# Feed-forward stage: one bank per group of inner columns, biases in one pass, the output by tile

### What is the reference?

```python
x = x + cross_attention(layernorm(x), ctx)
x = x + linear_attention(layernorm(x))
src = layernorm(x)
src = _ln(src + _moe_attn(src, ...), ln1_g, ln1_b)     # called y below
src2 = jax.nn.relu(src @ W1 + b1) @ W2 + b2
x = x + _ln(src + src2, ln2_g, ln2_b)
```

### Which lines change?

The feed-forward gets eight banks: four for the inner columns, two for the turned tiles (one per chunk of 128 features) and two for the output (one per token tile). All biases are added by four matmuls of 512 columns and two of 256, ahead of the turn of `y`; the first four multiply the parts of `b1` by marks (ones and zeros) that ScalarE makes in the expert stage. `hidden` runs for all groups, then `contract` for tile 0 and tile 1. Rounding and splitting of `y` go by chunk. The normalization uses two fused operations per tile in place of three plain ones, and the second one goes by tile. The last split of weights on VectorE moves from the end of the expert stage into the feed-forward. The warming transposes are 8 at the end of the expert stage and 6 and 10 in the feed-forward, in place of 38.

```diff
-WARM_TURNS_START, WARM_TURNS_X, WARM_TURNS_QK, WARM_TURNS_ATT = 9, (9, 3), 6, (16, 12)
+WARM_TURNS_START, WARM_TURNS_X, WARM_TURNS_QK, WARM_TURNS_ATT, WARM_TURNS_END = 9, (9, 3), 6, (16, 12), 8
...
+        def make_marks(act):
+
+            for half, rows in enumerate((slice(0, P // 2), slice(P // 2, P))):
+                for j in range(2):
+                    ins = nc.scalar.activation(g.ff_marks[rows, j], g.ones[rows, :].unsqueeze(1).to_broadcast([P // 2, OWN, P]), ACT.Copy, scale=1.0 if j == half else 0.0)
+            ins.then_inc(g.ff_marks_ready, 1)
...
+                        make_marks(act)
...
-            split_ff(dve, nc.vector, 3)
...
+            pe.wait_ge(o_split, LAST)
+            keep_warm(nc, g, gbank, WARM_TURNS_END)
...
-WARM_TURNS_FF = 38
+WARM_TURNS_FF = 6, 10
...
-        turn, outbank = bank("ff_turn"), bank("ff_outbank")
-        hbank = [bank(f"ff_hbank{i}") for i in range(2)]
...
+        turn, outbank = [bank(f"ff_turn{c}") for c in range(CH)], [bank(f"ff_outbank{t}") for t in range(OWN)]
+        hbank = [bank(f"ff_hbank{i}") for i in range(GROUPS_OF_CHUNKS)]
...
+            pool.wait_ge(y_rounded, CH)
...
-            act.wait_ge(y_turned, 1)
-            nc.scalar.activation(y_hi[:, :, :], turn[:, :], ACT.Copy).then_inc(y_rounded, 1)
+            for c in range(CH):
+                act.wait_ge(y_turned, c + 1)
+                nc.scalar.activation(y_hi[:, c], turn[c][:, 0:OWN * P], ACT.Copy).then_inc(y_rounded, 1)
             for k in range(GROUPS_OF_CHUNKS):
                 act.wait_ge(h_ready, k + 1)
-                if k >= 2:
-                    act.wait_ge(out_ready, k - 1)
-                nc.scalar.activation(h_hi[:, k % 2], hbank[k % 2][:, :], ACT.Relu).then_inc(h_rounded, 1)
-            find_root(1)
+                nc.scalar.activation(h_hi[:, k], hbank[k][:, :], ACT.Relu).then_inc(h_rounded, 1)
+            for t in range(OWN):
+                find_root(1 + t)
...
+            def centre(i, rows, gains):
+
+                k, tiles = NORMS[i]
+                for t in each(tiles):
+                    nc.vector.scalar_tensor_tensor(centred[:, k, t], rows[:, t], mean_var[:, k, t, 0:1], gains, ALU.subtract, ALU.mult).then_inc(centred_ready, 1)
...
+            def scale(i, added, to, done):
+                k, tiles = NORMS[i]
+                for t in each(tiles):
+                    dve.wait_ge(centred_ready, OWN * k + t + 1)
+                    nc.vector.scalar_tensor_tensor(to[:, t], centred[:, k, t], rstd[:, k, t:t + 1], added[t], ALU.mult, ALU.add).then_inc(done, 1)
...
-            gain(0, ln1_g, [ln1_b] * OWN, y, y_ready)
...
+            centre(0, g.src, ln1_g)
+            invert_root(0)
+            scale(0, [ln1_b] * OWN, y, y_ready)
+            for c in range(CH):
+                dve.wait_ge(y_rounded, c + 1)
+                nc.vector.tensor_tensor(y_lo[:, c], turn[c][:, 0:OWN * P], y_hi[:, c].bitcast(F32), ALU.subtract).then_inc(y_split, 1)
+            dve.wait_ge(g.ff_w_rounded, QHEADS)
+            nc.vector.tensor_tensor(g.ff_halves[1][3], g.wv_raw[:, 3], g.ff_halves[0][3].bitcast(F32), ALU.subtract).then_inc(g.ff_w_split[3], 1)
...
-            dve.wait_ge(out_ready, GROUPS_OF_CHUNKS)
             dve.wait_ge(y_ready, OWN)
-            nc.vector.tensor_tensor(res[:, :, :], outbank[:, :].rearrange("p (t d) -> p t d", t=OWN), y[:, :, :], ALU.add).then_inc(res_ready, 1)
-            dve.wait_ge(res_ready, 1)
-            normalize(1, res)
             dve.wait_ge(x_ready, 1)
-            gain(1, ln2_g, [x_biased[:, t] for t in range(OWN)], result, result_ready)
+            for t in range(OWN):
+                dve.wait_ge(out_ready, t + 1)
+                nc.vector.tensor_tensor(res[:, t], outbank[t][:, 0:DIM], y[:, t], ALU.add).then_inc(res_ready, 1)
+                dve.wait_ge(res_ready, t + 1)
+                find_deviation(1 + t, res)
+                centre(1 + t, res, ln2_g)
+                invert_root(1 + t)
+                scale(1 + t, [x_biased[:, t] for t in range(OWN)], result, result_ready)
 
...
+            def add_biases():
+
+                pe.wait_ge(g.ff_marks_ready, 1)
+                pe.wait_ge(g.ff_biases_split, 3)
+                for k in range(GROUPS_OF_CHUNKS):
+                    nc.tensor.matmul(hbank[k][:, :], g.ff_b1_parts[:, k * P:(k + 1) * P], marks[:, :, :, :].rearrange("p j t n -> p (j t n)"),
+                                     start=True, stop=False)
+                for t in range(OWN):
+                    nc.tensor.matmul(outbank[t][:, 0:DIM], marks[0:64, 0, 0], g.ff_b2_parts[:, t * DIM:(t + 1) * DIM], start=True, stop=False)
+
             def hidden(k):
-
-                if k >= 2:
-                    pe.wait_ge(h_split, k - 1)
                 for j in range(2):
                     f = slice((2 * k + j) * P, (2 * k + j + 1) * P)
-                    to = hbank[k % 2][:, j * OWN * P:(j + 1) * OWN * P]
-                    nc.tensor.matmul(to, g.ff_b1_parts[:, f], ones[:, :], start=True, stop=False)
+                    to = hbank[k][:, j * OWN * P:(j + 1) * OWN * P]
                     for d in range(CH):
-                        for w, part in ((g.ff_w1_hi, y_hi), (g.ff_w1_hi, y_lo), (g.ff_w1_lo, y_hi)):
-                            ins = nc.tensor.matmul(to, w[:, d, f], part[:, d], start=False, stop=(d == CH - 1 and w is g.ff_w1_lo))
+                        for w, part in ((g.ff_w1_hi, y_hi), (g.ff_w1_lo, y_hi), (g.ff_w1_hi, y_lo)):
+                            if k + j == 0:
+                                pe.wait_ge(y_split if part is y_lo else y_rounded, d + 1)
+                            ins = nc.tensor.matmul(to, w[:, d, f], part[:, d], start=False, stop=(j == 1 and d == CH - 1 and part is y_lo))
                 ins.then_inc(h_ready, 1)
 
...
+            def contract(t):
+                tokens = slice(t * P, (t + 1) * P)
+                for k in range(GROUPS_OF_CHUNKS):
+                    pe.wait_ge(h_split, k + 1)
+                    if k % 2 == 0:
+                        pe.wait_ge(g.ff_w_split[CH + k // 2], 1)
                     for c in range(2):
                         f = 2 * k + c
                         for part, w in ((h_hi, g.ff_w2_hi), (h_hi, g.ff_w2_lo), (h_lo, g.ff_w2_hi)):
-                            ins = nc.tensor.matmul(to, part[:, k % 2, c, tokens], w[:, f], start=False,
-                                                   stop=(t == OWN - 1 and f == FC - 1 and part is h_lo))
+                            ins = nc.tensor.matmul(outbank[t][:, 0:DIM], part[:, k, c, tokens], w[:, f], start=False, stop=(f == FC - 1 and part is h_lo))
                 ins.then_inc(out_ready, 1)
 
-            keep_warm(nc, g, outbank, WARM_TURNS_FF)
+            keep_warm(nc, g, turn[0], WARM_TURNS_FF[0])
+            add_biases()
+            keep_warm(nc, g, turn[0], WARM_TURNS_FF[1])
             for t in range(OWN):
                 pe.wait_ge(y_ready, t + 1)
                 for c in range(CH):
-                    ins = nc.tensor.transpose(turn[:, (OWN * c + t) * P:(OWN * c + t + 1) * P], y[:, t, c * P:(c + 1) * P], g.ident[:, :])
-            ins.then_inc(y_turned, 1)
-            pe.wait_ge(ones_ready, 1)
-            pe.wait_ge(y_split, 1)
+                    ins = nc.tensor.transpose(turn[c][:, t * P:(t + 1) * P], y[:, t, c * P:(c + 1) * P], g.ident[:, :])
+                    if t == OWN - 1:
+                        ins.then_inc(y_turned, 1)
             for half in range(CH):
                 pe.wait_ge(g.ff_w_split[half], 1)
-            pe.wait_ge(g.ff_biases_split, 2)
-            hidden(0)
             for k in range(GROUPS_OF_CHUNKS):
-                if k + 1 < GROUPS_OF_CHUNKS:
-                    hidden(k + 1)
-                contract(k)
+                hidden(k)
+            for t in range(OWN):
+                contract(t)
...
+        self.ff_marks, self.ff_marks_ready = sb("ff_marks", [P, 2, OWN, P], F32R), self.sem("ff_marks_ready")
...
+        self.ff_b1_raw = sb("ff_b1_raw", [P, FFN // 2])[:, :]
...
+        self.ff_b1_parts = self.wqk_hi[:, 0].rearrange("p s f -> p (s f)")
...
+    to["ff_b1"], to["ff_b2"] = ff["b1"].reshape(FC // 2, 2, P).transpose(1, 0, 2).reshape(2, FFN // 2), ff["b2"].reshape(1, DIM)
```

More of the change, by code:

```diff
@@ L1465, in round_ff_biases @@
         def round_ff_biases(act):
-            act.wait_ge(g.ff_biases_loaded, 16 * (2 + 2 * OWN))
+            act.wait_ge(g.ff_biases_loaded, 16 * (4 + 2 * OWN))
             act.wait_ge(wqk_split, QUARTERS)
@@ L1470, in round_ff_biases @@
             nc.scalar.activation(g.ff_b2_parts, g.ff_b2_raw, ACT.Copy).then_inc(g.ff_biases_rounded, 1)
+        def make_marks(act):
[3 more added lines that the diff above has]
+            ins.then_inc(g.ff_marks_ready, 1)
         def split_ff_biases(dve):
-            row = slice(32, 33)
-            for k, (parts, raw) in enumerate(((g.ff_b1_parts, g.ff_b1_raw), (g.ff_b2_parts, g.ff_b2_raw))):
```

(102 more changed lines are left out.)

### What does the profiler show before the change?

One profiled execution on the slowest core, in us unless ns is written; L12 is line 12 of the kernel. 1 busy time (PEld: TensorE's weight loads), 2 busy tenths in 40 slices (PEclk: granted clock), 3 DMA queues, 4 the chain that ended last, 5 costly groups with the idle time before them and its releaser, 6 DMA issues. The chain is left out here.

```text
span 695.5 us, 23761 instructions; the slowest of 8 cores (688.5 to 695.5 us)
## 1 busy us (share of the span) xinstructions
PE 634.4 (91%) x9735; PEld 565.7 (81%) x9735; DVE 467.5 (67%) x1010; ACT 402.3 (58%) x895; POOL 362.1 (52%) x564
## 2 busy tenths in 40 slices
PE   3899999999999999999999999897689899998985
PEld 2788998899899988998998989776577688886764
DVE  2565676665676665666766756587399998988743
ACT  3666776766767677677677676544323445443510
POOL 5575465464474562664665736241266486864500
PEclk9999999999999999999999999998599999999988
DMA  6352232331322222222121211000562052510000
GB/s 174 73 98 67 67 84 58 94 90 50 97 71 66 74 66 50 58 50 67 42 67 44 57 42 27 13 2 2 170 229 89 32 208 71 205 61 37 2 0 16
DMA packets 42535, 49.85 MB, mean 72 GB/s; under 512 B 24182, under 2 KB 27962, under 8 KB 42428
## 3 DMA queue, kind: packets, MB, share of 16 engines
q1 hardware_dynamic: 42428, 48.33, 25.4%
HBM read 45.94 MB, written 0.33 MB: 67 GB/s over the span
## 5 line engine op out<-in xcount | busy, mean ns | idle before, releaser
L402 POOL TENSOR_TENSOR xa_ctx_lo<-xa_ctx_ring,xa_ctx_hi 128x516 fp32r<-128x516 f32 x64 | 82.5, 1290 | 96.1 <-ACT xa_ctx_hi L539 96.1
L565 ACT ACTIVATE xa_probs<-xa_score,xa_neg_max 128x257 f32<-128x257 f32 x256 | 102.8, 483 | 31.7 <-DVE xa_neg_max L736 31.7
L731 DVE SCALAR_TENSOR_TENSOR xa_kT_lo<-xa_kbank,xa_bk,xa_kT_hi 128x258 fp32r<-128x258 f32 x128 | 61.5, 482 | 49.3 <-ACT xa_kT_hi L552 46.1
L740 DVE COPY xa_probsT<-xa_ptrans 128x512 f32<-128x512 f32 x63 | 43.5, 691 | 71.2 <-PE xa_ptrans L1080 70.8
L1046 PE MATMUL xa_kbank<-xa_ctx_hi,xa_wk_hi 128*128 128x258 f32 x256 | 79.4, 310 | 7.3 <-issue 3.7
L552 ACT ACTIVATE xa_kT_hi<-xa_kbank,xa_bk 128x258 fp32r<-128x258 f32 x128 | 61.3, 483 | 38.8 <-PE xa_kbank L1046 38.1
L736 DVE TENSOR_REDUCE xa_neg_max<-xa_score 128x2 f32<-128x514 f32 x128 | 82.0, 682 | 0.2 <-PE xa_score L1072 0.2
L1080 PE MATMUL xa_ptrans<-ident,xa_probs 128*128 128x128 f32 x508 | 76.2, 272 | 1.7 <-ACT xa_probsT L569 1.0
L1059 PE MATMUL xa_vbank<-xa_wv_hi,xa_ctx_hi 128*128 128x256 f32 x256 | 77.1, 301 | 0.0
L1046 PE MATMUL xa_kbank<-xa_ctx_hi,xa_wk_lo 128*128 128x258 f32 x256 | 72.8, 285 | 0.0
L1046 PE MATMUL xa_kbank<-xa_ctx_lo,xa_wk_hi 128*128 128x258 f32 x256 | 72.7, 284 | 0.0
(11 more groups left out here) (364 smaller groups left out, 1833.6 us busy)
## 6 DMA issues: line engine op xcount, KB each, us to landing
xa_ctx_ring<-in_ctxT SPq DMA_DIRECT2D x64, 258.0 KB, 3.0
mo_wv_raw<-in_mo_wv SPq DMA_DIRECT2D x16, 512.0 KB, 4.6
mo_wo_raw<-in_mo_wo SPq DMA_DIRECT2D x16, 512.0 KB, 4.6
xa_o_rows<-xa_o_part SPq DMA_DIRECT2D x248, 8.0 KB, 1.7
xa_v_last_rows<-v_last_dram SPq DMA_DIRECT2D x64, 34.0 KB
mo_wqk_raw<-in_mo_wqk SPq DMA_DIRECT2D x4, 512.0 KB, 5.0
mo_wv_raw<-in_ff_w SPq DMA_DIRECT2D x4, 512.0 KB
x<-in_x SPq DMA_DIRECT2D x14, 128.0 KB, 2.7
```

What stands on the lines that cost most here:

```text
L402: nc.gpsimd.tensor_tensor(ctx_lo[:, n % CTX_PARTS], ctx_ring[:, n % BPT], ctx_hi[:, n % CTX_PARTS].bitcast(F32), ALU.subtract).then_inc(ct ...
L565: nc.scalar.activation(probs[:, n % 2, gr], score[:, gr, 0:KEYS], ACT.Exp, bias=neg_max[:, gr:gr + 1]).then_inc(probs_ready, 1)
L731: nc.vector.scalar_tensor_tensor(kT_lo[:, n % 2, c], kbank[c][:, 0:KEY_COLS], bk[:, c:c + 1], kT_hi[:, n % 2, c].bitcast(F32), ALU.add, AL ...
L740: nc.vector.tensor_copy(probsT[:, 1], ptrans[:, :]).then_inc(pT_copied[1], 1)
```

### How fast was the old version?

| | |
|---|---|
| Time, median of 3 runs (lowest to highest) | 698.74 us (698.21 to 700.73) |
| The profiled execution's own time, and its span on the slowest core | 697.25 us, 695.5 us |
| Spans of cores 0 to 7, us | 695.1, 688.7, 693.5, 693.5, 695.5, 688.5, 688.7, 693.0 |
| Mean granted clock of cores 0 to 7 | 0.975, 0.985, 0.978, 0.973, 0.972, 0.985, 0.985, 0.978 |
| TensorE busy | 634.4 us (91%), 9,735 matmuls |
| VectorE, ScalarE, GpSimd busy | 467.5, 402.3, 362.1 us |
| `feed_forward` on the slowest core | first instruction at 662.05 us, last result at 693.1 us |

### Faster or slower?

New time over old: 0.9837, so faster.

| | before | after |
|---|---|---|
| Time, median | 698.74 us (698.21 to 700.73, 3 runs) | 687.89 us (687.51 to 688.14, 4 runs) |
| Ratio to before, 95% interval | | 0.9837 [0.9813, 0.9862] |
| Slowest core of the profiled execution | 695.5 us | 686.0 us |
| Stage on that core (core 4), first statistics to last result | 662.05 to 693.12, 31.1 us | 664.00 to 683.77, 19.8 us |
| The same on all eight cores | 28.2 to 32.6 us | 19.8 us |

The kernel is 1.6% faster: 10.9 us between the two medians. Some executions are slowed as a whole, such as one of the kernel before at 709.67 us, and are left out of every median given here.

What follows compares the result with a forecast made beforehand. The stage was taken as one chain, its middle bound by TensorE; the terms summed to 9.3 us, giving 686.2 us if the clock fall vanishes, 689.4 if not. Predicted 687.3 us, 8 times in 10 between 684.3 and 691.0.

Steps and rivals of the forecast that it cites:

- The biases: Eight bias matmuls on the feed-forward's chain, and the output's bias: moved under the first normalization, about 4.5 us go.
- The start: Before the first matmul: the wait after the turn of y loses about 1.1 us, fused normalization saves 1.0 us.
- The meeting of the engines: Last update of src, which waits for the 2.80 us weight split: without that split, less eight added transposes, 0.6 us go.
- The end by tile: After the last matmul, 5.3 us: with tile 0 finished under tile 1's contraction, some 3.2 us stay and 2.1 us go.
- The marks: Ones and zeros made by ScalarE: about 1.5 us where it has idle time, counted as zero.
- The clock: Core 4 at 0.50 for some 6.5 us of the stage, costing about 3.2 us; filled TensorE waits may end this.
- The 3.2 us: Cost put on core 4's clock at 0.50 for some 6.5 us of the stage.
- its two cases: Clock fall vanishes on the slow cores: 686.2 us; it does not: 689.4 us.
- The reason given: The change fills TensorE's waits before and in the stage, so the clock fall may vanish on the slow cores.
- The risk that was named: Thinner warming drops the clock for the whole matmul part, 11 us, and marks delay attention 1.5 us: 699 us.

### Why was the prediction right, and where its reason was too short?

The forecast was 687.3 us and the measured time is 687.89 us.

**The main cause.** Each group of 128 inner columns began with a bias matmul of 64 rows between matmuls of 128 rows. Eight of these on the critical chain cost 0.48 us each instead of 0.12, and they also took part in bringing TensorE's clock down to half. With nothing changed in the kernel before but these eight matmuls widened to 128 rows, the time fell from 699.47 to 693.94 us. That is 5.5 us (4.1 to 6.4 by the interval of the ratio), about half of the 10.9 us that the whole change brought: 2.9 us of shorter spacing (16.3 to 13.4 us on cores at full clock), the rest, some 2.6 us, put down to the clock. The Trainium skill, "TensorEngine Tiling (Array Packing)", section Tiling Modes, Key Properties, states that changing the tiling mode drains the engine. The traces agree: around a matmul of mode 64*128 the next starts stand 0.21, 0.31 and 0.22 us apart, around the same matmul in mode 128*128 they stand 0.12 us apart.

**The biases, forecast 4.5 us.** Measured on a core without a clock fall: 4.6 us, from 16.3 to 11.7 us of matmuls. This term was read directly off the spacing in the chain of waits (0.31 + 0.91 us against 0.70), and that is why it held. The prediction did not say why six matmuls behind a bias took 0.91 us. The runs did: it is the narrow shape, and 2.9 of the 4.6 us needed no new order of the work.

**The start, forecast 1.1 us for the shorter wait ahead of the first matmul and 1.0 us for the fused normalization.** Together 1.8 us were measured (6.6 to 4.75 us). Normalization gave 0.8 us: from the first statistics to the end of `y` 4.6 us before (662.05 to 666.67) and 3.8 us after (664.00 to 667.81). The fused operations take 0.44 us a tile where a plain one took 0.37. The wait gave the other 1.0 us: the first matmul now waits for the rounding of one chunk, 0.39 us, where it had waited for a rounding of 0.60 us and VectorE's split of 0.69 us behind it.

**The meeting of the engines, forecast 0.6 us.** From the end of the last matmul of the expert stage to the first statistics of the next: 1.64 us before (660.41 to 662.05), 1.17 us after, so 0.5 us.

**The end by tile, forecast 2.1 us.** Measured 2.0 us (5.3 to 3.3 us). VectorE, with two chains of 3.0 us one after the other, is what ends last: tile 1's results in its bank waited 0.4 us for it.

**The marks, counted as nothing.** ScalarE makes these ones and zeros in 1.4 us of idle time, and the stretch that holds them, from the last weight split of the attention's output to the row maximum, took 2.9 us before and after. What was not counted is that the biases now need three one-row splits on VectorE instead of two, in front of the attention's row sum: 4.19 us became 4.37 us from row maximum to attention, 0.2 us on every core.

**The clock, forecast as between 0 and 3.2 us, of which 687.3 us takes 2.1.** The fall is gone: no core of eight fell in the matmuls of the stage, where four of eight had fallen and lost 1.5 to 4.4 us each. The terms so far give 4.6 + 1.8 + 2.0 + 0.5 - 0.2 = 8.7 us; 10.9 us were measured, which leaves some 2.2 us for the clock. All executions together agree. These are the spans of the fastest and of the slowest core, each as a mean over the executions:

| Kernel | Fastest core | Slowest core |
|---|---|---|
| before (19 executions, on two chips) | 688.0 us | 697.4 us |
| before, waits filled (9) | 687.7 us | 694.2 us |
| before, bias matmuls widened (4) | 684.4 us | 691.9 us |
| changed (4) | 679.1 us | 686.1 us |

The whole change took 8.9 us off the fastest core, close to the 8.7 us summed above, and 11.3 off the slowest. Filled waits took 0.3 us off the fastest core and 3.2 us off the slowest; widened bias matmuls took 3.6 and 5.5 us off.

The 3.2 us were read off one core and are too large for the slowest of eight. Core 4 itself lost 2.9 us in the stage (31.1 against 28.2). Without any fall core 0, which began the stage last of all (663.05 us), would have ended it at 691.3 us, 1.9 us before core 4's 693.1. Nor were the 7 us between core 4 and the three fastest cores a sign of this fall: 4 of them were there when the stage began (662.05 against 658.0 to 658.2 us). No row led to the 2.1 us that the forecast took between its two cases, so that they match the 2.2 us is luck.

The reason given, that waits are filled, was half of it. The fall stayed away just as well with the waits untouched and the bias matmuls widened. In the changed kernel it stayed away even with eight matmuls of 64 rows put back in the chain, and it came back on all cores when the kernel lost its 24 warming transposes. The Trainium skill, "TensorE: Matmul & The Clock Gate", Part 1, describes a clock that is 1.2 GHz when the engine idles and 2.4 GHz when it is busy. The traces show these two levels, but not that simple link: on core 3 of the kernel before TensorE was busy for all of a stretch of 5.00 us at half clock, in the matmuls that follow its wait of 1.46 us.

**The risk that was named** was that thinner warming would halve the clock for the whole matmul part, 11 us, and that the marks would hold up the attention by 1.5 us. Neither came about with 24 transposes, and without any the matmul part grew by no more than 2.4 us (11.7 to 14.1 on the worst core).

Open: each trace gives eight cores of one execution, and a core's clock differs from one execution to the next. That the widened biases alone keep the clock is seen on eight of eight cores, and the slowest core of the other executions bears it out; how much idleness the stage bears with them isn't known. Why a core falls and its neighbour doesn't stays open too. The shares of the normalization, the meeting and the end are read from rows; no run took one of them back alone.

### What carries over to other kernels?

Look at the shape that the profile prints for every matmul on the chain: one with half the rows between full ones costs two changes of shape, here 0.36 us more than if zeros had filled it up. Pad it, which is the cheap fix, or take it out of the chain. A stage that is identical on all cores is best measured by itself, since a sum of rows then holds to some tenths; the time of the slowest core holds the falls of the clock besides.

### What did the runs show of the hardware?

- A matmul with zeros in half of its 128 rows is faster in place than one of 64 rows: eight of them took the stage from 19.8 to 20.6 us, the narrow ones to 23.3 us.
- The clock is kept by either remedy alone: waits filled, or narrow matmuls gone. With waits short or filled, narrow matmuls brought no fall on any of eight cores, in the kernel before as in the changed one. With the waits of the kernel before, the fall came beside the narrow matmuls (four cores of eight) and not beside wide ones (none of eight); in the changed kernel without its warming transposes, where TensorE was busy for only 2.73 of the 4.90 us ahead of the matmuls, it came with no narrow matmul in the chain, on all eight. Where it came in the kernel before, it cost 1.5 to 4.4 us a core.
- Part of a fall is free: on a core of the changed kernel without warming some 2.5 of 6.8 us at half clock lay ahead of the matmuls, where TensorE mostly waited and the stretch grew by 0.2 us; the stage grew by 1.9 us, and 0.4 us of that came back, as the meeting of the engines was shorter (0.78 us against 1.17).
